# Two multi-head attention stages: the output joins x first in VectorE's step, second scores run five steps behind the first, turned queries have two buffers

### What is the reference?

```python
q, k, v = heads(xn @ Wq + bq), heads(ctx @ Wk + bk), heads(ctx @ Wv + bv)   # xn = layernorm(x)
# L0: f32, rotary positions on q and k, 4 causal heads and 12 with a window of 63
# L2: bf16 dense products, causal with a key mask
attn = softmax(where(allowed, q @ k.T / 4, -inf))
x = x + merge(attn @ v) @ Wo + bo
```

### What does the change do?

`LAG` goes from 3 to 5, and the product with v (`VALUES`), `NORMALISE`, `TURN_O` and the last step follow by two steps; the output's offset stays. The turned queries `qT` get two buffers, so that ScalarE's copy into them waits only for the first scores of the batch before last. The queries are flipped one step earlier; in the rounded form the keys too. VectorE adds the output to x as the first thing of its step, ahead of the maxima, where it was the last thing.

```diff
-    LAG = 3
+    LAG = 5
...
-        self.qT, self.qmT = (s.sb(n, [P, self.CHUNKS, SEQ], self.dt) for n in ("qT", "qmT"))
+        self.qT, self.qmT = [s.sb(f"qT{i}", [P, self.CHUNKS, SEQ], self.dt) for i in range(2)], s.sb("qmT", [P, self.CHUNKS, SEQ], self.dt)
...
-        to = self.kT[b % 2] if keys else self.qT
+        to = (self.kT if keys else self.qT)[b % 2]
...
-            if b:
-                act.wait_ge(self.scores_done, 2 * self.PAIRS * (b - 1) + 2 * self.PAIRS * (half + 1) // self.halves)
+            if b >= 2:
+                act.wait_ge(self.scores_done, 2 * self.PAIRS * (b - 1))
...
-        FLIP_Q, FLIP_K = ((-2,), (-1,)) if rounded else ((-2, 0), (-1, 2))
-        NORMALISE, TURN_O, OUT = (9, 13), 14, 21
-        FIRST, LAST = STATS, N + PAIRS
+        FLIP_Q, FLIP_K = ((-3,), (-2,)) if rounded else ((-3, 0), (-1, 2))
+        NORMALISE, TURN_O, OUT = (11, 15), 16, 21
+        FIRST, LAST = STATS, N + PAIRS + 2
...
-        AGAIN, VALUES = 2, 5
+        AGAIN, VALUES = 2, 7
...
                 for step in range(FIRST, LAST + 1):
+                    if (b := out_due(step - 1)) is not None:
+                        tile = x[:, 2 * b:2 * b + 2, :]
+                        if rounded:
+                            dve.wait_ge(sem["out_kept"], b + 1)
+                            link(nc.vector.tensor_tensor(prod[:], prod[:], spread(bo[:], 1, [P, 2, DIM]), ALU.add))
+                            nc.vector.tensor_tensor(tile, tile, prod[:], ALU.add).then_inc(sem["x_ready"], 1)
+                        else:
+                            dve.wait_ge(sem["out_done"], b + 1)
+                            dve.wait_ge(sem["bias_added"], b + 1)
+                            nc.vector.tensor_tensor(tile, tile, ring.bank(number["out", b])[:].rearrange("p (t d) -> p t d", t=2),
+                                                    ALU.add).then_inc(sem["out_kept"], 1)
                     if 0 <= step < N:
                         att.maxima(nc, dve, link, step, C)
...
```

More of the change, by code:

```diff
@@ L285, in scores @@
                     lo = self.skip(first + j) if t else 0
-                    ins = nc.tensor.matmul(self.psS[:, j, t * P + lo:P + 2 * t * P], self.qT[at, c, t * P:(t + 1) * P],
+                    ins = nc.tensor.matmul(self.psS[:, j, t * P + lo:P + 2 * t * P], self.qT[b % 2][at, c, t * P:(t + 1) * P],
                                            self.kT[b % 2][at, c, lo:(t + 1) * P], start=(t == 0 or not self.rounded), stop=not self.rounded,
@@ L944, in _ @@
                         ins.then_inc(sem["xn_ready"], 1)
[L945 to L955, removed]
         s.again()
```

### What did one profiled run look like?

One profiled execution on the slowest core, in us unless ns is written; L12 is line 12 of the kernel. 1 busy time (PEld: TensorE's weight loads), 2 busy tenths in 40 slices (PEclk: granted clock), 3 DMA queues, 4 the chain that ended last, 5 costly groups with the idle time before them and its releaser, 6 DMA issues. The chain is left out here.

```text
span 2501.7 us, 38221 instructions
## 1 busy us (share of the span) xinstructions
PE 1832.7 (73%) x13038; PEld 1445.6 (58%) x13038; DVE 1512.7 (60%) x4130; ACT 1092.0 (44%) x2288; POOL 646.1 (26%) x513
## 2 busy tenths in 40 slices
PE   3988657883745458746888597687868878489997
PEld 2555457882432224425555476455647756389997
DVE  2655455663568756755767554577755422578886
ACT  0433315660124436734655433465643233156664
POOL 1000014763530010004333011333301111045553
PEclk8988858996886668968999799799989989589999
DMA  2000018873100010010000000100010010367773
GB/s 92 14 7 4 19 47 221 193 164 99 42 21 0 0 42 15 6 39 36 1 1 1 36 0 1 38 1 1 1 36 1 0 57 34 126 209 222 230 225 79
DMA packets 51708, 147.83 MB, mean 59 GB/s; under 512 B 10824, under 2 KB 25680, under 8 KB 47440
## 3 DMA queue, kind: packets, MB, share of 16 engines
q1 hardware_dynamic: 33872, 121.50, 14.3%
q0 software_dynamic: 17664, 24.13, 5.7%
HBM read 124.63 MB, written 20.97 MB: 58 GB/s over the span
## 5 line engine op out<-in xcount | busy, mean ns | idle before, releaser
L1795 DVE TENSOR_TENSOR f_weights_low<-f_weights_raw,f_weights_high 128x1024 fp32r<-128x1024 f32 (+2 forms) x115 | 171.4, 1491 | 71.4 <-ACT f_weights_high L1714 70.7
L1672 PE MATMUL f_bank<-f_x_high,f_weights_high 128*128 128x256 f32 x690 | 205.7, 298 | 10.3 <-DVE f_weights_low L1795 5.5
L1672 PE MATMUL f_bank<-f_x_low,f_weights_high 128*128 128x256 f32 x690 | 201.3, 292 | 0.0
L1672 PE MATMUL f_bank<-f_x_high,f_weights_low 128*128 128x256 f32 x690 | 200.8, 291 | 0.0
L1563 POOL DMA_INDIRECT f_rows_got<-rows,f_source x92 | 136.5, 1484 | 131.5 <-DVE f_target L1879 89.6
L351 ACT ACTIVATE x_probsT<-x_scores_turned 128x768 f32<-128x768 f32 (+1 forms) x128 | 98.8, 772 | 160.6 <-PE x_scores_turned L304 80.4
L506 ACT ACTIVATE a_probs<-a_masked,a_negmax 128x128 f32<-128x128 f32 (+1 forms) x256 | 113.3, 444 | 123.5 <-DVE a_negmax L494 120.6
L1714 ACT CAST f_weights_high<-f_weights_raw 128x1024 fp32r<-128x1024 f32 (+2 forms) x115 | 145.2, 1264 | 6.4 <-DMA f_weights_raw<-in_L_experts 5.3
L1672 PEld LDWEIGHTS f_bank<-f_x_high,f_weights_high 128*128 128x128 f32 x690 | 138.8, 201 | 11.4 <-issue 6.9
L1672 PEld LDWEIGHTS f_bank<-f_x_low,f_weights_high 128*128 128x128 f32 x690 | 138.9, 201 | 0.0
L1672 PEld LDWEIGHTS f_bank<-f_x_high,f_weights_low 128*128 128x128 f32 x690 | 138.5, 201 | 0.0
(11 more groups left out here) (442 smaller groups left out, 5661.4 us busy)
## 6 DMA issues: line engine op xcount, KB each, us to landing
f_weights_raw<-in_L_experts SPq DMA_DIRECT2D x23, 1408.0 KB, 6.8
f_weights_raw<-in_L_experts SPq DMA_DIRECT2D x23, 768.0 KB, 5.9
f_weights_raw<-in_L_experts SPq DMA_DIRECT2D x23, 514.0 KB, 3.9
f_weights_raw<-in_L_experts SPq DMA_DIRECT2D x23, 512.0 KB, 4.7
x_ctxT<-in_ctxT SPq DMA_DIRECT2D x36, 256.0 KB, 2.7
f_wqkv<-in_L_wqkv SPq DMA_DIRECT2D x3, 1536.0 KB, 6.3
rows<-f_ln_out SPq DMA_DIRECT2D x8, 512.0 KB, 2.7
w_ffn_weights<-in_L_ffn SPq DMA_DIRECT2D x4, 768.0 KB, 4.4
```

The costliest lines, as they stand in the source:

```text
L1672: ins = nc.tensor.matmul(bank[:, f % 2 * BLOCK:(f % 2 + 1) * BLOCK], a[b % 2][:, at:at + P], m[:, b % 2, k, :], start=(k == 0 and i == 0), ...
L1795: nc.vector.tensor_tensor(wL[b % 2][:, columns], raw[b % 2][:, columns], wH[b % 2][:, columns].bitcast(F32), ALU.subtract).then_inc(sem["w ...
```

### What were the times without the change?

| | |
|---|---|
| timed runs, median (lowest to highest) | 2505.41 us (2499.5 to 2508.57) |
| profiled execution: time, span | 2503.6 us, 2501.7 us |
| busy in the span: PE, DVE, ACT, POOL | 73%, 60%, 44%, 26% |
| mean granted TensorE clock of the span | 0.859 |
| in L0, 240 to 260 us: PE, DVE, ACT busy of 20 us | 17.59, 13.99, 7.06 us, clock 1.00 |
| in L2, 1020 to 1040 us: PE, DVE, ACT busy of 20 us | 16.07, 14.67, 14.40 us, clock 0.91 |

### What was predicted before the run?

TensorE was taken to bound both stages, so its waits are what they pay: 20 and 31 us less, 6, 6 and 10 us more, about 29 us net. Forecast 2477 us, range 2456 to 2498.

### What happened to the run time?

Run time stayed within half a per cent, down by 0.26%.

The changed kernel takes 2499.61 us (2491.09 to 2502.91, median of 20 runs) against 2505.31 us (2496.63 to 2512.05) for the kernel before: ratio 0.9974, 95% interval 0.9963 to 0.9984. That is 5.7 us gained, where 28 were forecast. The traced execution of the changed kernel is one of its faster ones (2493.53 us, span 2491.6 us), so its trace shows more gain than the median does.

A forecast was written before the change was run, and what follows sets the result against it.

The forecast's parts named there:

- the wait for the output's bank in L0: L0: TensorE's 13.8 us wait in five batches goes nearly whole with the addition first, in two batches outside the stretch too.
- the wait for the queries turned again: L0: the second scores' wait of 6.9 us goes because two more steps lie between.
- the waits for those queries and for the turned keys: L2: waits of 18.4 us for the queries and 12.4 us for the keys lose their cause, 31 us in all.
- VectorE has 5 us or more of 20 to spare: Both stages, steady stretches: TensorE is busy 16 to 18 of 20 us, VectorE and ScalarE have 5 us or more spare.
- 6 us for the addition ahead of the maxima: L2: the addition delays maxima and next scores by about 1 us in each of eight batches, a cost of some 6 us.
- 10 for waits for maxima and exponentials: L2: with TensorE tighter, single score buffers let part of the gain return as waits, perhaps 10 us.
- The forecast's own way to slower: Waits only pass to the maxima; nothing gained, additions and drain cost 15 us: 2520 us; chance of slower 0.07.
- fill and drain: Both stages: two steps each in fill and drain run only one kind of scores, costing perhaps 3 us a stage.

### Why was the prediction wrong?

Forecast were 2477 us, 28 less than before; the kernel took 2499.6, 5.7 less (ratio 0.9974, interval 0.9963 to 0.9984). The direction was right, but largely by a term that the forecast did not have: in the traces TensorE's busy time in the two stages fell by 13.2 us at a higher granted clock, and its idle time, on which the whole sum rested, by 1.1.

The main cause: TensorE's idle time hardly fell. In the two attentions together it was 99.1 us before and 97.9 after. Waits of some 39 us went, and nearly as much came back, in L2 mostly as waits for work on VectorE that the change itself had put in the way, in L0 in the main as waits that an earlier flip of the queries brought. Two runs show what this gave away. With only that one flip in L0 put back, the kernel took 2488.3 us, 17.1 less than before. With the normalising (VectorE's division of the products with v by the sums of the exponentials) two steps later, on free steps, and the addition of the output last in L2, the L2 stage took 175.7 us instead of 190.8. These two, 11.4 us of median time and 15.0 of a traced stage, would cover the 22.6 us that were missing; they were not run together, and the later normalising would have to stay out of L0, which it made 25.6 us slower.

- **The forecast: the wait for the output's bank in L0 goes nearly whole, 13.8 us. Right, and sized too small.** After each of the five waits, of 2.0 to 2.95 us, TensorE had run at half clock, 1.2 GHz, for 3.4 to 10.2 us, 37.5 us in all. With the addition moved alone, the L0 stage fell from 280.0 to 256.5 us, 15.1 us of it in busy time, and the kernel took 2488.6 us, less than with the whole change. The forecast counted the wait and not the clock behind it. (It also expected the wait in two more batches; the trace before has it in these five only.) The Trainium skill, "TensorE: Matmul & The Clock Gate", Part 1, gives the clock two levels, 1.2 and 2.4 GHz, the lower after idling. The trace agrees on the levels, with windows at 0.50 and 1.00; that the clock also falls behind much shorter waits is told at the end.

- **The forecast: the wait for the queries turned again, 6.9 us in L0, goes with two more steps of lag. Wrong.** It read 8.2 us afterwards under the same name. Five steps of lag did give that copy its slack; what then ended the wait was the exponentials, which free the single pair of banks of the second scores. One such wait, first in the kernel before, then in the changed one:

```profile
153.66 0.81 ACT L351 ACTIVATE x_probsT<-x_scores_turned 128x768 f32<-128x768 f32 x1 [2.71 <-PE x_scores_turned L304]
...
154.37 0.37 ACT L264 COPY x_qmT<-x_work 128x256 f32<-128x256 f32 x1
...
154.94 0.34 PE L286 MATMUL x_scores<-x_kT,x_qT 16*128 16x128 f32 x1 [0.67 <-ACT x_qmT L264]
```

```profile
159.25 0.81 ACT L351 ACTIVATE x_probsT<-x_scores_turned 128x768 f32<-128x768 f32 x1 [2.73 <-PE x_scores_turned L304]
...
159.96 0.37 ACT L264 COPY x_qmT<-x_work 128x256 f32<-128x256 f32 x1
160.31 0.34 PE L286 MATMUL x_scores<-x_kT,x_qT 16*128 16x128 f32 x1 [0.44 <-ACT x_qmT L264]
```

  Before, TensorE starts 0.20 us after the copy's end (154.37 and 0.37 make 154.74). Afterwards it starts at 160.31, before the copy named as its releaser ends (159.96 and 0.37 make 160.33), and 0.25 us after the exponentials' end at 160.06. A releaser that is still at work is not the releaser. In the kernel before, too, the exponentials had ended only 0.27 us ahead of the copy, so by an estimate from these lines freeing the copy could take only about 0.2 us off this wait; that stood in the trace before.

- **The forecast: in L2 the waits for those queries and for the turned keys lose their cause, 31 us. Right as to the waits**, which fell from 30.8 to 5.4 us, and wrong as to the gain, 2.5 us. The step that failed is the premise that VectorE has 5 us or more of 20 to spare, and with it the price of what comes back: 6 us for the addition ahead of the maxima and 10 for waits for maxima and exponentials. The spare time is there over the batch and not in each step. The next first scores wait for the maxima, so VectorE's time counts step by step. The change filled some of its steps: the addition, held up by ScalarE's copy, went ahead of the maxima (a wait of up to 1.5 us a batch), and the normalising, two steps later with the lag, fell on the step of the bias additions (1.48 us a batch) and on that of the layer norm (0.99 us). Waits for the maxima rose by 18.2 us, for the layer norm's output by 4.9 and for the exponentials by 2.0, 25 us where 16 were allowed. The addition's 6 us were about right: put last again in L2, it gave 4.5 and 5.2 us back in two runs. The normalising's new place was not in the sum at all: moving it to free steps gave 9.8 us of L2 back. The forecast's own way to slower, that the waits only pass to the maxima, which nothing shortens, thus came true in L2 for its first half. Its second half did not: with the normalising and the addition moved, the waits for the maxima fell from 19.3 to 6.6 us, so the loop of scores and maxima is not what held L2 near 190 us.

- **The forecast: fill and drain cost perhaps 3 us a stage. Not far off.** From the last first scores to the end of the stage it was 23.5 us before and 28.2 after in L0, 21.5 and 26.3 in L2: 4.7 and 4.8 us more. Most of that is work moved there from the batches: TensorE's idle time in these stretches grew by 0.9 and 1.3 us.

- **Not in the forecast: the earlier flip in L0.** It asks for the rotated queries one step sooner than VectorE has them: 0.57 us a batch, 4.0 in all, and a further 0.44. A batch at full clock took 28.4 us with it and 27.2 without. With the lag of three and only the addition moved it took 27.4, so two more steps of lag bought L0 some 0.2 us a batch.

What stays open: what the flip costs L0 over the whole stage. With the whole change L0 took 11.6 us more than with the addition alone, 4.7 of it idle time and 6.9 busy time at a lower clock. With the flip put back the traced stage fell by 2.2 us only, since more of its fill ran at half clock. Stretches of half clock fell differently in each traced execution. Also open is why the clock rose in L2.

### What carries over to other kernels?

When a lag or an offset moves, go through the cycle step by step and see on which already loaded steps of every engine the moved work lands; a mean of spare time over the batch says nothing where each step hands on to the next. Price a wait of TensorE with the clock in the windows behind it, and check a named releaser's end against the start that it is said to release; then look for what ends next behind it, since the wait shrinks only to that. Of a change in several parts, time the parts: here one of them alone was worth more than all together (19.5 us against 5.7).

### What did the runs show of the hardware that was not expected?

TensorE's clock fell without any long wait. With the normalising two steps later still than in the changed kernel, L0 had 2.1 us less idle time than there and still took 25.6 us more, since its clock was 0.81 instead of 0.92. In one batch waits of 0.34, 0.57 and 0.89 us, which ended at 157.82, 159.67 and 165.21 us, stood ahead of a stretch at 0.50 from 166.3 us on that lasted some 14 us. The changed kernel kept 1.00 behind waits of 0.78, 0.57, 0.44 and 0.72 us between 152 and 163 us. Nor do these waits alone decide: in the changed kernel the same two, of 0.78 and 0.57 us, the second ending 1.8 us after the first, left the clock at 1.00 behind 154.78 us and behind 183.16 us, and it fell to 0.50 at 211.6 us, for 3.4 us, behind the same pair ending at 211.54. By what rule it falls is open.
